# A chained attention, mixer and adapter-FFN kernel: its opening rewritten (lengths by matrix products, nine cache blocks a sample, one search for last writers, query norms in the exponent, twin score buffers)

## The edit

**Lengths:** one load of 32 lengths; shift, mask and conversions on 32 rows; PE products with constant 0/1 tables (k32) spread them to the shapes wanted. k96 now follows k32 and half of x on ACT's queue. **Cache blocks:** nine blocks a sample are loaded (72 rows); indices still cover eleven. **Lookups:** tile 0's is issued first, then the writers' blocks, then tile 0's loads, then the other three. **Last writers:** a 96x96 comparison and PE products find, for all tiles at once, which writes nobody later overwrites; the result appears on 32 rows, one a sample, without a pass through DMA, and one shift and one `place` serve all. **Scratch:** two tensors in place of four, and one copy of the new rows in place of three. **Queries:** rotated but not normalised; the norm becomes a factor of the exponent (`qscale`), spread by PE. Products with cosines and sines stay apart; PE adds them while turning. **Twin buffers:** group 1 has its own `k_t`, `mask`, `prob`, `p_near`, `prob_near` and `o_t`. **Mixer:** eight DMAs on SP's queue place diagonal blocks in zeroed tiles; its two halves are composed in START and in FIRST. **Splits:** eleven pieces instead of seven, in other places. **POOL:** loads of tile 1 move behind the gathers of groups 0 and 1.

```diff
-SLOTS = 12
+OLD = 9
+SLOTS = 11
+WIDTH = SLOTS * BLOCK
+BK = BT * OLD
 BP = BT * SLOTS
-TILE_ROWS = BP * BLOCK
+TILE_ROWS = BK * BLOCK
...
 START_ORDER = (
-    [("mask", 0), ("kt", 0), ("scores", 0), ("mask", 1), ("split", "a"), ("den", 0), ("index", 1), ("pt0", 0),
-     ("pt1", 0), ("kt", 1), ("scores", 1), ("mask", 2), ("pv", 0), ("den", 1), ("gather", 0), ("load", 2), ("split", "gu0"),
-     ("wo", 0), ("pt0", 1), ("mix", 0), ("pt1", 1), ("xt", 0), ("pv", 1), ("gather", 1), ("xf", 0),
-     ("wo", 1), ("split", "b"), ("mix", 1), ("xt", 1), ("xf", 1), ("split", "gu1")])
+    [("mask", 0), ("kt", 0), ("scores", 0), ("mask", 1), ("kt", 1), ("den", 0), ("first", 0), ("high", "a"), ("high", "g0"),
+     ("scores", 1), ("pt0", 0), ("prod", 0), ("pt1", 0), ("den", 1), ("gather", 0), ("gather", 1), ("load", 2),
+     ("low", "a"), ("low", "g0"), ("pv", 0), ("pt0", 1), ("wo", 0), ("high", "b0"), ("pt1", 1), ("mix", 0), ("pv", 1),
+     ("xt", 0), ("xf", 0), ("low", "b0"), ("wo", 1), ("high", "u0"), ("low", "u0"), ("mix", 1), ("xt", 1), ("xf", 1),
+     ("high", "b1"), ("low", "b1"), ("mask", 2)])
 FIRST_ORDER = (
-    [("warm", 16, 2), ("use", "a"), "lora", "adapt", ("use", "gu0"), ("use", "b"), "gate0", ("winner", 2),
-     ("kt", 0), "up0", ("scores", 0), ("mask", 1), "gate1", "up1", ("den", 0), "gate2", ("winner", 3), ("pt0", 0), ("pt1", 0),
-     "up2", "gate3", ("split", "d"), ("pv", 0), "up3", ("wo", 0), ("use", "gu1"), "gate4", ("index", 2), ("mix", 0),
-     ("gather", 0), ("load", 3), "up4", "gate5", ("split", "ad"), ("split", "bd"), "up5", ("index", 3), ("kt", 1),
+    [("use", "a"), "lora", "adapt", ("use", "g0"), "gate0", ("first", 1), ("use", "u0"), ("use", "b1"), "up0",
+     ("kt", 0), ("prod", 1), ("scores", 0), ("mask", 1), ("split", "g1"), "gate1", "up1", ("den", 0), ("split", "u1"), "gate2",
+     ("pt0", 0), ("pt1", 0), "up2", "gate3", ("pv", 0), "up3", ("wo", 0), ("use", "g1"), "gate4", ("mix", 0),
+     ("gather", 0), ("load", 3), ("use", "u1"), "up4", ("split", "d0"), "gate5", "up5", ("kt", 1), ("split", "d1"),
...
 (SP)
-            window_rows(0)
             scatter_rows(0)
+            sp.wait_ge(mix_eye, 1)
+            for n in range(2):
+                sp.dma_start(mix_rows[n, :, :], mix_raw[:, n, :]).then_inc(mix_out, 16)
             new_rows(0)
             new_rows(1)
+            sp.wait_ge(zero_set, 2)
+            mix_blocks()
...
+            sp.wait_ge(new_out, 32)
+            sp.dma_start(rows_of[1][TILE_ROWS:, :].rearrange("(p f) c -> p (f c)", p=P),
+                         rows_of[0][TILE_ROWS:, :].rearrange("(p f) c -> p (f c)", p=P)).then_inc(new_copied, 16)
             scatter_rows(1)
+            gate_up("g1", Wg, 0, upper)
+            gate_up("u1", Wu, 1, upper)
+            sp.wait_ge(mixer_psum, 2)
...
+            for t in range(2, NT):
+                for r in R:
+                    sp.wait_ge(kv_in[r], 16 * (GB + 1) * (t - 1))
+                scatter_rows(t)
...
 (POOL)
+            pool.wait_ge(tidx_ready, 1)
+            find_blocks(0)
...
+            pool.wait_ge(blk_in[0], 16)
             load_blocks(0)
+            for t in range(1, NT):
+                find_blocks(t)
...
-            load_blocks(1)
...
             for r in R:
                 prepare(r, r)
+            load_blocks(1)
...
 (ACT)
+            act.dma_start(k32[:, :], c32).then_inc(k32_in, 16)
+            act.dma_start(xs[:, 0:4, :], x[0:16, :, :].rearrange("(g s) t d -> (s t) g d", s=GB)).then_inc(x_in[0], 16)
+            act.dma_start(k96[:, :], c96).then_inc(k96_in, 16)
...
-                            last = act.activation(v, v, ACT.Exp, bias=ntop[r][:, j:j + 1], scale=SCALE,
+                            last = act.activation(v, v, ACT.Exp, bias=ntop[r][:, j:j + 1], scale=qscale[:, n, j:j + 1],
...
 (DVE)
+            rope_table(1)
+            for i in range(2):
+                k_products(i)
+            dve.wait_ge(later_psum, 1)
+            dve.scalar_tensor_tensor(alive[:, :], later_writes, 0.0, written[:, :], ALU.is_equal, ALU.mult
+                                     ).then_inc(alive_ready, 1)
+            for t in range(NT):
+                dve.wait_ge(blk_in[t], 16)
+            then(dve.tensor_copy(blk_f[:, :], blk_i[:, :]))
+            dve.tensor_tensor(blk_diag[:, :, :], over(ident[0:BP, 0:BP], 1, NT), over(blk_f[:, :], 2, BP), ALU.mult
+                              ).then_inc(bdiag_ready, 1)
+            k_finish(0)
+            for i in range(2, 4):
+                k_products(i)
...
+            dve.wait_ge(mix_in, 32)
+            dve.tensor_scalar(mix_raw[:, :, ::T + 1], mix_raw[:, :, ::T + 1], 1.0, None, ALU.add).then_inc(mix_eye, 1)
+            k_finish(1)
+
+            dve.wait_ge(rows_psum, 1)
...
+            for i in range(3):
+                q_products(i)
+            q_sums(3)
+            mean_squares(SUMS, NG * G, NG * (G + H))
+            q_rotate(3)
...
 (PE)
+                for n in range(2):
+                    for h in range(GS):
+                        dst = bank[QT_BANKS[i]][:, n * GS * P:(n + 1) * GS * P].rearrange(
+                            "p (s h t) -> p h s t", s=GB, h=GS)[:, h, :, :]
+                        for k, part in enumerate((q_cos, q_sin)):
+                            last = pe.matmul(dst, part[:, 2 * i + n, h * KH:(h + 1) * KH], ident, start=(k == 0),
+                                             stop=(k == 1))
...
                 if stage == "kt":
                     pe.wait_ge(kv_in[r], (pair + 1) * (GB + 1) * 16)
-                    if first:
-                        pe.wait_ge(qt_ready, NPAIR if r else 1)
...
+                    if first and r == 0:
+                        pe.wait_ge(place_ready, 1)
+                        pe.wait_ge(bias_ready, 1)
+                        pe.wait_ge(qscale_ready, 1)
+                        pe.wait_ge(sq_ready, 8)
+                        pe.wait_ge(q_used, NPAIR)
+                    elif first:
+                        pe.wait_ge(qt_ready, 3)
```

More of the change, by code:

```diff
@@ L61, in layout, with window_slots @@
     return where, at
[L64 to L68, removed]
+C128, C128_N = layout([("ident", P), ("pair", 2), ("sample", GB), ("eye", T), ("tok", 1), ("adapter", 1),
+                       ("freq", HALF), ("hide", SPAN), ("posbig", SPAN)])
+C96, C96_N = layout([("slot", 1), ("table", NT), ("wnum", 1), ("wbase", 1), ("off", BLOCK), ("wslot", 1), ("wrow", 1),
+                     ("later", NW)])
+C32, C32_N = layout([("tile", NT), ("spread_slot", NW), ("spread_writer", NW), ("four", NG), ("eye32", B),
+                     ("spread_four", P), ("group", GB * NG), ("own", WIDTH)])
+def window_slots():
+    return [(b, j) for j in range(SLOTS) for b in range(BT)]
 def tables():
@@ L816, in steps @@
                         ffn(step, m)
-                    elif step[0] == "split":
+                    elif step[0] in ("split", "high"):
                         take_high(step[1])
+                    elif step[0] == "prod":
+                        act.wait_ge(mixer_psum, step[1] + 1)
+                        act.copy(mixer[:, 4 * step[1]:4 * step[1] + 4, :].rearrange("p g c -> p (g c)"),
+                                 bank[MIX_BANKS[step[1]][1]][:, :]).then_inc(mixer_ready, 1)
                     elif step[0] in STAGES:
@@ new lines, in _ @@
+            k_finish(1)
+            dve.wait_ge(rows_psum, 1)
+            won, own = small("rows", B), c3("own")
+            then(dve.scalar_tensor_tensor(moved_by[:, :], won, float(TILE_ROWS - 1), own, ALU.add, ALU.subtract))
+            then(dve.scalar_tensor_tensor(moved_by[:, :], won, 0.0, moved_by[:, :], ALU.is_gt, ALU.mult))
+            then(dve.tensor_tensor(rows[:, :], moved_by[:, :], own, ALU.add))
+            width = WIDTH
+            for k in (3, 2, 1, 0):
+                width -= 1 << k
+                last = dve.copy_predicated(rows[:, 0:width], over(bits[:, k], 1, width), rows[:, 1 << k:width + (1 << k)])
+                if k:
+                    then(last)
@@ new lines, in _ @@
+            last.then_inc(rows_psum, 1)
+            project_q(1)
+            project_q(2)
+            project_q(3)
+            pe.wait_ge(wo_in, 64)
+            for h in range(GS):
+                for a in range(2):
+                    last = pe.transpose(bank[7][:, h * D + a * P:h * D + (a + 1) * P], wo_raw[:, a, h, :], ident)
+            last.then_inc(w_psum, 1)
+            pe.wait_ge(shift_ready, 1)
+            at = SMALL["place"][1]
+            pe.transpose(bank[0][:, at:at + B], rows[:, 0:P], ident[0:B, 0:B])
@@ L1269, in _, with compose @@
-            pe.wait_ge(bias_ready, 1)
-            pe.wait_ge(mixer_ready, 1)
+            def compose(half):
+                pe.wait_ge(firstt_ready, half + 1)
+                if half:
+                    pe.wait_ge(x3_ready, 1)
+                for g in range(4):
+                    last = pe.matmul(bank[MIX_BANKS[half][1]][:, g * P:(g + 1) * P], first_t[:, 4 * half + g, :],
```

(2 more changed lines are left out.)

990 lines of the change are left out of this document (487 added, 503 removed), and 4 rows, old and new, of the table FIRST_ORDER.

## The computation

```python
x = x + attention(x, table, lens)      # 8 query heads, 4 key heads of 32; blocked cache
x = x + einsum('bct,bcd->bdt', x, w1[cond])
x = x + einsum('bct,bcd->bdt', x, w2[subj]) + side[subj][:, :, None]
x = x + lora_ffn(x, adapter=subj)      # silu(gate) * up, down; rank 16; hidden 1024
```

## Baseline

| what | value |
|---|---|
| median of 3 runs | 284.97 us (284.14 to 288.67) |
| profiled execution | 284.45 us, its span 282.6 us |
| busy share PE, DVE, ACT, POOL | 76%, 58%, 38%, 30% |
| mean granted TensorE clock | 0.879 |

### Profiler output for the unedited kernel

One profiled execution on the slowest core, in us unless ns is written; L12 is line 12 of the kernel. 1 busy time (PEld: TensorE's weight loads), 2 busy tenths in 40 slices (PEclk: granted clock), 3 DMA queues, 4 the chain that ended last, 5 costly groups with the idle time before them and its releaser, 6 DMA issues.

```text
span 282.6 us, 5090 instructions
## 1 busy us (share of the span) xinstructions
PE 215.8 (76%) x1973; PEld 195.9 (69%) x1973; DVE 164.3 (58%) x492; ACT 107.7 (38%) x306; POOL 85.0 (30%) x93
## 2 busy tenths in 40 slices
PE   1679611875173886487599998999998999989996
PEld 1568510864162576386588888898988898979995
DVE  0498988854655379767638248448338546335432
ACT  0556504066337441541317126247126246122320
POOL 0462011672407783311714333324243003000000
PEclk9999965555577799758879999999999999999999
DMA  5747899996898992890398940120030000010001
GB/s 120 181 103 167 132 194 263 169 371 231 129 223 196 162 242 70 123 236 4 93 222 133 242 133 1 34 64 0 19 116 1 2 0 2 2 38 0 2 0 37
DMA packets 77969, 31.52 MB, mean 112 GB/s; under 512 B 69577, under 2 KB 74441, under 8 KB 77129
## 3 DMA queue, kind: packets, MB, share of 16 engines
q1 hardware_dynamic: 71456, 18.80, 31.0%
q0 software_dynamic: 3072, 11.81, 16.1%
q10 hardware_dynamic: 3416, 0.59, 1.3%
HBM read 22.51 MB, written 11.80 MB: 121 GB/s over the span
## 4 chain that ended last, share of the span: by engine, by line
PE 42%; DVE 24%; ACT 9%; DMA 7%; SPq 6%; issue 5%; POOL 5%; ACTq 1%; DVEq 0%; POOLq 0%
PE bank L1362 29%; DVE prob L1045 5%; SPq L507 4%; ACT prob L767 4%; PE bank L1311 3%; DMA len_b<-in_lens 3%; PE bank L1348 2%; POOL prob L627 2%; DMA near<-rows_of,near_i 2%; DVE row_b L968 2%; DMA rows_of<-far_probs 2%; SPq L499 2%; POOL far L613 2%; DVE gu_low L1143 2%; PE bank L1287 1%
## 5 line engine op out<-in xcount | busy, mean ns | idle before, releaser
L613 POOL DMA_INDIRECT far<-rows_of,far_i x32 | 36.8, 1149 | 37.5 <-PE bank L1335 14.4
L1362 PE MATMUL bank<-xf_high,gu_high 128*128 128x256 f32 x128 | 40.4, 316 | 0.0
L627 POOL TENSOR_TENSOR prob<-prob,rden 128x512 f32<-128x512 f32 x16 | 16.8, 1048 | 78.6 <-DVE rden L1056 78.6
L1362 PE MATMUL bank<-xf_high,gu_low 128*128 128x256 f32 x128 | 37.7, 295 | 0.0
L1362 PE MATMUL bank<-xf_low,gu_high 128*128 128x256 f32 x128 | 37.6, 294 | 0.0
L767 ACT ACTIVATE prob<-prob,ntop 128x160 f32<-128x160 f32 x64 | 26.5, 415 | 17.9 <-DVE ntop L1051 17.9
L1080 DVE SCALAR_TENSOR_TENSOR gs<-th,bank 128x256 f32<-128x256 f32 x32 | 13.4, 420 | 32.7 <-ACT th L802 32.3
L1362 PEld LDWEIGHTS bank<-xf_high,gu_high 128*128 128x128 f32 x128 | 25.8, 202 | 1.4 <-issue 0.9
L1362 PEld LDWEIGHTS bank<-xf_low,gu_high 128*128 128x128 f32 x128 | 25.9, 203 | 0.2
L1362 PEld LDWEIGHTS bank<-xf_high,gu_low 128*128 128x128 f32 x128 | 25.8, 201 | 0.0
L802 ACT ACTIVATE th<-bank 128x256 f32<-128x256 f32 x32 | 11.9, 379 | 33.3 <-PE bank L1362 33.3
(11 more groups left out here) (201 smaller groups left out, 560.0 us busy)
## 6 DMA issues: line engine op xcount, KB each, us to landing
rows_of<-early SPq DMA_DIRECT2D x32, 192.0 KB, 4.8
xs<-in_x SPq DMA_DIRECT2D x2, 512.0 KB, 7.3
rows_of<-far_probs SPq DMA_DIRECT2D x2, 512.0 KB, 7.3
gu_raw<-in_Wg SPq DMA_DIRECT2D x2, 512.0 KB, 6.9
gu_raw<-in_Wu SPq DMA_DIRECT2D x2, 512.0 KB, 7.3
d_raw<-in_Wd SPq DMA_DIRECT2D x1, 1024.0 KB, 9.4
out<-xs SPq DMA_DIRECT2D x8, 128.0 KB, 1.8
far<-rows_of,far_i POOLq DMA_INDIRECT x32, 2.9
```

Of the source, the lines that this page charges most:

```text
L613: pool.indirect_dma_start(far[r][:, s, :], None, rows_of[t], bass.IndirectOffsetOnAxis(ap=far_i[:, GB * n + s:GB * n + s + 1], axis=0)).th ...
L627: pool.tensor_tensor(v, v, over(scale, 2, P), ALU.mult).then_inc(prob_ready, 1)
L1362: last = pe.matmul(dst, w[a], x[b], start=start and n == 0, stop=stop and n == 2)
```

## On the chip

Change in run time: -7.7%.

The changed kernel takes **262.97 us** (261.01 to 263.1, four runs) where the kernel before took 284.56 (283.81 to 288.67) beside it: a ratio of 0.923, 95% interval 0.917 to 0.929. Forecast were 249, with a range of 238 to 267. The profiled execution took 262.86 us, with a span of 260.9.

A forecast was written before the change was run, and what follows sets the result against it. PE bounds the loops (busy 41.13 of 42.93 us), so all gain lies ahead of 165.46: opening -13.4, first pair -10.5, first FFN -12.1, in sum -36.0 from 284.45, gave 248.5, forecast 249 us; range 238 to 267.

The forecast's parts named there:

- the two slower rivals: Whole run: second tile's transfers set the pace (258.5) or first FFN gains nothing (261); together 0.33, upper end 267.
- The first FFN, 64.1 us ... say 52: First interleaved FFN: 42.93 of a loop plus 7.3 DVE excess plus 2.2 mixer product, 52 us (bounds 45 and 64), -12.1.
- the first FFN gains nothing: 261: First FFN: PE idles at new waits for splits and gathers, falls to 1.2 GHz, stays slow; 261 us, chance 0.13.
- the third rival: SP's queue: new wait for the second mixer product delays Wd, Ad and every later scatter; slower, 291 us, chance 0.03.
- Nine blocks: Opening: rows per scatter fall from 96 to 72, so scatters cost 11.76 x 0.75 = 8.8 us and end at 28.2.
- The opening, 51: Start to first key transposes: 64.36 us becomes 51 (bounds 48 and 56), -13.4.
- The other three signs: PE's first key transposes wait for queries; second pair's gathers land late for PE; ACT waits for weights in first FFN.
- The first pair, 26.5: First pair's attention: 37.0 less 12.6 (second index 2.87, overlap 7.7, split 2.05) plus 2.1 makes 26.5 us (24 to 33).
- The overlap of the halves: First pair: second half's chain, keys turned to exponents done, runs beside the first half's normalising; 7.7 us saved.
- The port shared by DVE and POOL: First pair: DVE working while POOL normalises costs 0.8 us (0 to 3); full blocking would be 4 us, sum 252.
- Exponents by a per-row factor: ACT's exponents: scale and negative maximum by a per-row factor cost nothing; ACT, busy 17.54 of 42.93 us, hides slower ones.
- The second rival: Second tile's transfers set the pace: gathers for the next pair come at 93.5, 9.5 us late; 258.5 us, chance 0.20.

## Review

### Why the range held and the number did not

The range held because its upper end, 267, was set by the two slower rivals; the forecast by itself was let reach only to 256, and 262.97 lies outside that.

**The step that failed: "The first FFN, 64.1 us ... say 52".** The term was built from engine work: a loop, 7.3 us of DVE's excess and 2.2 of the mixer product. In sum that is about right: with the two waits out of the way the stretch takes 53.9. That the rest is DVE's excess is not shown: DVE was busy 33.3 us there, and not the 31.2 of the forecast. What was missed are queues. The rival "the first FFN gains nothing: 261", given 0.13, has the time. It named PE idling at new waits and a clock that stays at 0.87, and both happened. It expected the waits to be PE's own, for splits and gathers; they were one queue further back, as PE waited for POOL's probabilities.

**The slack behind SP's wait for the second mixer product.** The mechanism of the third rival was there, smaller: Ad behind the wait (16.62 us and not the 12.45 of the earlier trace rows), the third tile's scatter behind Ad. The slack was reckoned at the wrong reader. "The first loop wants its keys at 128" asks when PE needs the gathered keys, and for that there was time: in the kernel with POOL's order changed they are gathered 8 us later, at no loss. The first to suffer is whoever stands behind the waiting gather on POOL's queue, and that is group 3's normalising. The prediction asked what stands behind SP's wait and did not ask it of POOL's.

**Nine blocks.** Priced at 11.76 x 0.25 = 2.9 us of scatter in the opening; that much is there (2.6 for two blocks of eleven, against the profile whose opening ends at 50.02). The 7 us in the first FFN were not in the sum. With eleven blocks the change gains 4.0% and with nine 8.3% (ratios 0.960 and 0.917): two blocks of eleven are half of it, mostly in a stretch where they were not priced.

**The opening, 51 against 48.15.** In the first profile every step came in the forecast order and 1 to 4 us early: index at POOL 7.12 (10.4), first load 11.32 (13.1), scatters from 18.41 for 9.59 us (19.4, 8.8), new rows stored at 30.66 (32.5), landed at 35.4 (39), keys turned 12.0 us after the first gather's issue (12). These rows of POOL, SP and the chain hold it:

```profile
7.12 1.17 POOL L642 DMA_INDIRECT blk_i<-in_table,tidx  x1 [4.40 <-DVE tidx L895]
```

```profile
18.41 9.59 SPq L555 DMA_DIRECT2D rows_of<-early  x8
28.04 2.49 SPq L584 DMA_DIRECT2D mix_rows<-mix_raw  x2
30.66 0.99 SPq L565 DMA_DIRECT2D rows_of<-far_probs  x2
```

```profile
1.67 4.71 DMA k<-in_c
...
31.14 4.25 DMA rows_of<-far_probs
...
47.50 8.01 DMA near<-rows_of,place_i
```

The start was too pessimistic: between landings of 1.9 and 8.3 us the table took 4.71. The order in the queue is real: with the table first, it landed 2.4 us after issue and not 4.9, and the index came 2.35 us sooner, not the 4 that were named. The rule of the Trainium skill, "DMA: Bandwidth & Descriptors", section "Queues, rings and completion order" (descriptors are consumed in ring order), agrees with that number; the run's time did not change.

The first of the prediction's signs of being wrong, first gathers that wait for the index and not for the new rows, did come, in some profiles. The first gather in the first profile of the changed kernel and in the second:

```profile
36.17 0.96 POOL L685 DMA_INDIRECT far<-rows_of,place_i  x1 [15.20 <-DMA rows_of<-far_probs]
```

```profile
38.07 0.96 POOL L685 DMA_INDIRECT far<-rows_of,place_i  x1 [16.89 <-DVE place_i L1035]
```

On PE's queue `place` stands behind the query projections, whose last 24 products were these, first and second profile:

```profile
27.64 5.45 PE L1241 MATMUL bank<-w_vkq,x_t 128*128 128x256 f32 x24
```

```profile
30.61 5.47 PE L1241 MATMUL bank<-w_vkq,x_t 128*128 128x256 f32 x24
```

From 26 to 30 us PE was granted a clock of 1.00 (2.4 GHz) in the first and 0.50 (1.2 GHz) in the second, and eight projection products just before took 1.99 and 3.78 us. The index was taken over at 33.93 and at 36.93. The forecast had it 3.5 us ahead of the new rows; in fact two paths end the opening close together, and which is last changes from profile to profile. In the kernel with the table first the first gather waited for the index too (at 38.38). The other three signs did not come: PE's first key transposes waited for the near gather (2.29 us), the second pair's for no gather, and ACT waited inside the first FFN for PE and DVE alone.

**The first pair, 26.5 against 28.17, right by two errors.** The overlap of the halves was credited with 7.7 us and is worth at most 2.6 (28.17 and 29.44 with it, 30.8 without), and by the timed runs nothing that shows. What remains, 37.0 to 30.8, is 6.2 us; the other terms (2.87 and 2.05 saved, 2.1 added) make 2.8. Where the other 3.4 come from was not tried. A term that the forecast lacks is PE's clock: 0.68 in this stretch before and 0.88 and 0.75 after, with PE busy 20.03 us before and 16.87 and 18.47 after; how much of that lies on the path is not shown. The forecast laid two chains side by side and forgot that their steps take turns on DVE and ACT: whichever is first in the order holds the other.

**The port shared by DVE and POOL.** 0.8 us were taken for the first pair. In the kernel unaltered one of the four large multiplies was longer, 1.40 against 1.04 us, and the small one behind it, 1.38 against 0.40: 1.3 in sum. The full blocking that was worked out beside the Trainium skill's "SBUF — State Buffer", section "Who interferes with whom", 4 us, did not come. The rows say why: only these two met weight splits of DVE.

```profile
66.86 1.40 POOL L699 TENSOR_TENSOR prob<-prob,rden 128x512 f32<-128x512 f32 x1 [0.52 <-DVE rden L1109]
68.21 1.38 POOL L700 TENSOR_TENSOR prob_near<-prob,rden 128x128 f32<-128x128 f32 x1
```

```profile
66.69 0.66 DVE L1196 TENSOR_TENSOR a_low<-a_raw,a_high 128x512 fp32r<-128x512 f32 x1
67.27 2.06 DVE L1196 TENSOR_TENSOR gu_low<-gu_raw,gu_high 128x1024 fp32r<-128x1024 f32 x1
```

The large multiply ended 0.91 us after the first split, the small one 0.26 after the second, and the second split took 2.06 us where the next of its shape took 1.22. So where two such instructions met, they look like taking turns; what the 4 us had wrong is that every multiply would meet one.

**Exponents by a per-row factor**, costed at nothing since "ACT ... would hide a slower one": 93 ns each, of which 1.8 us are shown in the loops and the tail. The prediction's "nothing in the change touches them" was wrong by that. ACT was busy less than half of a loop, but the probabilities that PE turns wait for the eight in a row; taking the factor away shortened the loops, so part of that length is on the chain. A share of busy time was taken for slack.

The second rival, the second tile's transfers at 258.5, did not occur in that form: PE's second pair of key transposes (83.25 us) shows no wait for gathers.

### What to carry to other kernels

When a wait moves, ask three times who stands behind it: on the engine that waits, on the engine that waits for that one, and once more; here it went SP to POOL to PE, and changing the place of two steps in POOL's order and one in DVE's won 8 to 10 us. Put what the bottleneck engine waits for ahead of prefetches on every in-order queue, and never cost a change of operand at nothing because its engine has idle time: look whether the instruction is on a chain. Two waits in one stretch hide each other, so remove them singly *and* together before a theory is dropped.

### What was not expected of the hardware

- An exponent on ACT with a column of factors took 508 ns, with a constant 415, for the same 128x160; both had a column as bias.
- A small lookup through POOL took 6.3 us from issue to the load that needs it when issued at 4.92, and 4.3 when issued at 7.27: both landed at about the same time.
- Eight scatters of the first tile took 9.6 to 10.7 us with 72 rows and 13.5 with 88, those of the second tile 8.3 to 9.4 and 12.3: both somewhat more than in proportion to their bytes (13.0 and 11.5 from the longest), while 96 rows took 11.76 in the kernel before, at another point of the opening.
